# Four graph layers on one core: node types carried by the first layer's gathers, a two-block sort table advanced on TensorE, x + relu(b) on GpSimd

**Trace summary.** How to read it: one execution, slowest core, us unless ns; L and a number is a source line. 1 busy time by engine, 2 the same in 40 slices (tenths; PEclk the granted TensorE clock), 3 DMA queues, 4 the chain that set the end, 5 groups by cost and what they waited for, 6 DMA issues and landing times. The chain is left out here.

```text
span 4947.5 us, 79951 instructions
## 1 busy us (share of the span) xinstructions
PE 3743.5 (76%) x14561; PEld 1987.6 (40%) x14561; DVE 3767.0 (76%) x13713; ACT 2384.2 (48%) x5150; POOL 3311.4 (67%) x3225
## 2 busy tenths in 40 slices
PE   2357777688888878888886999999999994566664
PEld 0012222355555534444443444444444442333333
DVE  6778888666666578888885999999999994665554
ACT  0001111355555456666663555555555554555554
POOL 5767777677777766666665456566565646777776
PEclk9998888798999978888887999999999996666656
DMA  0014444455555544444554122222222221222221
GB/s 21 0 43 113 111 112 112 118 159 157 157 160 161 144 126 139 145 142 144 147 149 99 54 67 64 64 75 68 70 73 68 77 58 35 47 48 47 48 48 34
DMA packets 682550, 458.37 MB, mean 93 GB/s; under 512 B 163970, under 2 KB 603784, under 8 KB 682474
## 3 DMA queue, kind: packets, MB, share of 16 engines
q1 hardware_dynamic: 316074, 174.97, 13.8%
q0 software_dynamic: 102400, 151.49, 11.2%
q10 hardware_dynamic: 264000, 131.10, 8.8%
HBM read 279.77 MB, written 197.02 MB: 96 GB/s over the span
## 5 line engine op out<-in xcount | busy, mean ns | idle before, releaser
L444 POOL DMA_INDIRECT mem_x<-row,sidx x600 | 630.2, 1050 | 561.6 <-DVE row L670 348.9
L438 POOL DMA_INDIRECT xs<-mem_x,gidx x600 | 626.4, 1044 | 322.2 <-issue 190.1
L438 POOL DMA_INDIRECT xd<-mem_x,gidx x600 | 611.4, 1019 | 183.0 <-issue 176.0
L412 POOL DMA_INDIRECT arena<-in_ntype,arena x400 | 405.9, 1015 | 171.4 <-issue 92.2
L444 POOL DMA_INDIRECT out_x<-row,sidx x400 | 407.9, 1020 | 139.7 <-issue 121.0
L1053 ACT ACTIVATE arena<-bank 128x512 f32<-128x512 f32 (+1 forms) x300 | 199.5, 665 | 509.4 <-PE bank L1518 193.3
L1048 ACT ACTIVATE arena<-arena 128x128 f32<-128x128 f32 x800 | 329.4, 482 | 182.5 <-DVE arena L498 180.1
L1048 ACT ACTIVATE hs<-xs,nb,rs 128x128 f32<-128x128 f32 x800 | 328.6, 481 | 152.6 <-DVE nb L498 145.8
L1361 PE MATMUL bank<-arena,ident 128*128 128x512 f32 x400 | 271.4, 766 | 166.0 <-ACT arena L1048 165.7
L835 DVE SCALAR_TENSOR_TENSOR arena<-arena,bank 128x512 f32<-128x512 f32 (+1 forms) x600 | 371.9, 670 | 15.7 <-PE bank L1412 8.6
L1255 PE MATMUL bank<-ident,hs 128*128 128x128 f32 x800 | 166.3, 343 | 233.0 <-ACT hs L1048 232.6
(11 more groups left out here) (228 smaller groups left out, 9876.9 us busy)
## 6 DMA issues: line engine op xcount, KB each, us to landing
mem_x<-arena ACTq DMA_DIRECT2D x300, 256.0 KB
arena<-in_x SPq DMA_DIRECT2D x200, 256.0 KB
kb<-in_keys SPq DMA_DIRECT2D x150, 256.5 KB
mem_x2n<-arena ACTq DMA_DIRECT2D x100, 256.0 KB
arena<-mem_x2n SPq DMA_DIRECT2D x100, 256.0 KB
out_x<-arena ACTq DMA_DIRECT2D x100, 256.0 KB
arena<-mem_edge_kinds SPq DMA_DIRECT2D x100, 256.0 KB, 3.5
arena<-in_skeys SPq DMA_DIRECT2D x200, 64.0 KB, 2.9
```

The source lines that it names most:

```text
L412: pool.indirect_dma_start(out=tyi[:, m, k:k + 1], out_offset=None, in_=ntype, in_offset=bass.IndirectOffsetOnAxis(ap=recs[:, m, k:k + 1], ...
L438: pool.indirect_dma_start(out=dst[:, t, :], out_offset=None, in_=table, in_offset=bass.IndirectOffsetOnAxis(ap=index[:, t:t + 1], axis=0), ...
L444: pool.indirect_dma_start(out=table, out_offset=bass.IndirectOffsetOnAxis(ap=sidx[:, b, t:t + 1], axis=0), in_=row[:, b, t, :], in_offset= ...
```

**Timings so far.**

| | before |
|---|---|
| median of 3 runs | 4948.15 us |
| span of the profiled execution | 4947.5 us |
| PE busy | 3743.5 us (76%) |
| DVE (VectorE) busy | 3767.0 us (76%) |
| ACT (ScalarE) busy | 2384.2 us (48%) |
| POOL (GpSimd) busy | 3311.4 us (67%) |
| DMA | 458.37 MB, mean 93 GB/s |

**Reference program.**

```python
h = relu(layernorm(x)); x = x + relu(segment_sum(h[src], dst) @ W + b)                       # layer 0
h = relu(layernorm(x)); x = x + h @ Wres + bres + relu((h + segment_sum(h[src], dst)) @ W1 + b1) @ W2 + b2
h = relu(layernorm(x)); x = x + typed_attention(h, src, dst, node_type, edge_type)           # layer 2
h = relu(layernorm(x)); x = x + edge_attention(h, edges=(src, dst))                          # layer 3, target is src
```

**Modification.** The sort index is split at 256 instead of 128: the low part has 256 columns, the high part HIB = 200. The table is kept as two blocks of 128 rows x 200 columns, side by side, 400 columns in all. In the placing loop TensorE now adds the tile's histogram and the old table (through the identity) in one bank, and ScalarE copies the sum back to SBUF in one of two buffers; VectorE no longer adds. The pick reads 200 columns, positions are formed for two tiles at once. The type gathers are gone from both loops: the node type lies in a 129th column of a widened copy of x, `xt` (132 columns), layer 0 gathers from it, and ScalarE takes the type column out of every group; the transposes of all types stand behind layer 0. x + relu(b) is one GpSimd addition per group of 512 nodes, half of the groups ahead of the scatter loop and one in every fourth tile of it; loads and stores of these groups are issued by SyncE.

```diff
+XW = D + 4
+LOB = 256
-    NHI = max(NP // P, P)
+    HIB = NP // LOB
+    CHUNKS = LOB // P
+    NHI = CHUNKS * HIB
# SyncE
+            for t in range(4):
+                sort_keys(t)
+            for j in range(NGN // 2):
+                move_p(j)
+            for t in range(NT):
+                if t + 4 < NT:
+                    sort_keys(t + 4)
+                if t % 4 == 1:
+                    move_p(NGN // 2 + t // 4)
# GpSimd
-            pipeline(pool, NT // 4, [(0, 0, source_types), (1, 0, source_types)])
-                gather_types(m, 1)
-            pipeline(pool, NT // 4, [(0, 0, sort_scatter), (1, 0, sort_scatter)])
+            def sum_p(j):
+                pool.wait_ge(p_in[j % 4], 16 * (j // 4) + 16)
+                freed(pool, p_out[j % 4], 16 * (j // 4))
+                nc.gpsimd.tensor_tensor(out=yn[:, j % 4], in0=xn[:, j % 4], in1=relu_b0, op=ALU.add).then_inc(p_sum, 1)
+            for j in range(NGN // 2):
+                sum_p(j)
+            for t in range(NT):
+                if t % 4 == 1:
+                    sum_p(NGN // 2 + t // 4)
+                if t % 2 == 0:
+                    pool.wait_ge(R["pos"], t // 2 + 1)
+                    pool.sem_inc(pool_turn, 1)
+                pool.indirect_dma_start(out=rec, out_offset=bass.IndirectOffsetOnAxis(ap=posi[:, t % 4:t % 4 + 1], axis=0),
+                                        in_=ends[:, t, :], in_offset=None).then_inc(R["scat"][t % 4], 16)
-            edge_stage("l0", x, [x1], 2)
+            edge_stage("l0", xt, [x1], 2)
# VectorE, both loops
-                nc.vector.tensor_scalar(OL[:, b, :], cnt[:, 0:P], lo[:, bass.ds(t, 1)], None, ALU.is_equal)
-                nc.vector.tensor_scalar(OH[:, b, :], cnt[:], hi[:, bass.ds(t, 1)], None, ALU.is_equal)\
+                nc.vector.tensor_scalar(OL[:, b, :], cnt[:], lo[:, bass.ds(t, 1)], None, ALU.is_equal)
+                nc.vector.tensor_scalar(OH[:, b, :], cnt[:, 0:HIB], hi[:, bass.ds(t, 1)], None, ALU.is_equal)\
# VectorE, placing
-                freed(dve, R["tile"], t - 1)
+                freed(dve, R["run"], t - 1)
-            def place_add(i, m):
-                nc.vector.tensor_tensor(out=table[:], in0=table[:], in1=bank[:, 4 + m % 2, 0:NHI], op=ALU.add)\
-                  .then_inc(R["tab"], 1)
+            def place_row(i, m):
                 t = node(i, m)
                 dve.wait_ge(R["look"], t + 1)
+                nc.vector.scalar_tensor_tensor(
+                    out=pick[:], in0=cnt[:, 0:HIB], scalar=hi[:, bass.ds(t, 1)], in1=bank[:, 6 + m % 2, 0:HIB],
+                    op0=ALU.is_equal, op1=ALU.mult, accum_out=pos0[:, m:m + 1]).then_inc(R["pick"], 1)
+            def place_pair(i, b):
+                dve.wait_ge(R["pick"], 4 * i + 2 * b + 2)
+                for m in range(2 * b, 2 * b + 2):
+                    freed(dve, R["scat"][m], 16 * i)
+                nc.vector.scalar_tensor_tensor(out=posi[:, 2 * b:2 * b + 2], in0=pos0[:, 2 * b:2 * b + 2], scalar=1.0,
+                                               in1=rank[:, 2 * b:2 * b + 2], op0=ALU.add, op1=ALU.add).then_inc(R["pos"], 1)
-            pipeline(dve, NT // 4, [(c, lag, work) for c in range(2) for lag, work in
-                                    ((0, place_hots), (0, place_rank), (1, place_add), (1, place_row),
-                                     (4, target_types))], own)
+            pipeline(dve, NT // 4, [(0, 0, place_hots), (0, 1, place_row), (None, 1, place_pair), (0, 0, place_rank),
+                                    (1, 0, place_hots), (1, 1, place_row), (1, 0, place_rank)], own)
# ScalarE, placing
+            def place_running(i, m):
+                t = node(i, m)
+                act.wait_ge(R["run"], t + 1)
+                freed(act, R["look"], t)
+                nc.scalar.activation(running[:, 1 - m % 2, :], bank[:, 4 + m % 2, 0:NHI], ACT.Copy).then_inc(R["copy"], 1)
+            pipeline(act, NT // 4, [(0, 0, place_turned), (0, 0, place_running), (1, 0, place_turned), (1, 0, place_running)])
# ScalarE, layer 0
+                    if l == "l0":
+                        act.wait_ge(*S["src"][b].count(16 * T * (i + 1)))
+                        for n, rows_ in ((0, xs), (NT, xd)):
+                            nc.scalar.activation(tycol[:, bass.ds(at(i, b) * T + n, T)],
+                                                 rows_[:, b, :, D:D + 1].rearrange("p t a -> p (t a)").bitcast(I32), ACT.Copy)
# TensorE
+            def add_tile(n, m, first, last):
+                for c in range(CHUNKS):
+                    ins = nc.tensor.matmul(bank[:, n, c * HIB:(c + 1) * HIB], OL[:, m % 2, c * P:(c + 1) * P], OH[:, m % 2, :],
+                                           start=first and c == 0, stop=last and c == CHUNKS - 1)
+                return ins
+            def place_turn(i, m):
                 t = node(i, m)
                 pe.wait_ge(R["one"], t + 1 + NT)
                 freed(pe, R["oltc"], t)
+                for c in range(CHUNKS):
+                    last = nc.tensor.matmul(bank[:, 3, c * P:(c + 1) * P], OL[:, m % 2, c * P:(c + 1) * P], identb[:],
+                                            start=True, stop=True)
+                last.then_inc(R["olt"], 1)
+            def place_add(i, m):
+                t = node(i, m)
+                freed(pe, R["copy"], t)
+                add_tile(4 + m % 2, m, True, False)
+                pe.wait_ge(R["copy"], t + 1)
+                nc.tensor.matmul(bank[:, 4 + m % 2, 0:NHI], ident[:], running[:, m % 2, :], start=False, stop=True)\
+                  .then_inc(R["run"], 1)
             def place_look(i, m):
                 t = node(i, m)
                 pe.wait_ge(R["oltc"], t + 1)
+                freed(pe, R["pick"], t - 1)
+                for c in range(CHUNKS):
+                    last = nc.tensor.matmul(bank[:, 6 + m % 2, 0:HIB], OLT[:, m % 2, c, :],
+                                            running[:, m % 2, c * HIB:(c + 1) * HIB], start=(c == 0), stop=(c == CHUNKS - 1))
+                last.then_inc(R["look"], 1)
-            pipeline(pe, NT // 4, [(c, lag, work) for c in range(2) for lag, work in ((1, place_look), (0, place_tile))]
-                     + [(None, 0, rows_p)])
+            pipeline(pe, NT // 4, [(c, lag, work) for c in range(2)
+                                   for lag, work in ((0, place_turn), (0, place_add), (1, place_look))])
```

More of the change, by code:

```diff
@@ L90, in pipeline, with gnn @@
     turns(eng, n, turn, own)
-def gnn(nc, NP, EP, edge_ends, x, eidx, keys, skeys, etypes, ntype, w, scratch, out):
+def gnn(nc, NP, EP, edge_ends, x, xt, eidx, keys, skeys, etypes, ntype, w, scratch, out):
     NGN, NGE = NP // G, EP // G
     NT = EP // P
-    NHI = max(NP // P, P)
+    HIB = NP // LOB
+    CHUNKS = LOB // P
+    NHI = CHUNKS * HIB
     HALF = NGE // 2
@@ L137, in gnn @@
         idx_all = sb("idx_all", [P, NGE * 12], I32)
-        xs = sb("xs", [P, 2, T, D]); xd = sb("xd", [P, 2, T, D])
+        xs = sb("xs", [P, 2, T, XW]); xd = sb("xd", [P, 2, T, XW])
         gidx = sb("gidx", [P, 2, 8], I32); sidx = sb("sidx", [P, 2, T], I32)
@@ L179, in gnn @@
         lo = view([P, NT]); hi = view([P, NT]); digit = view([P, NT], I32); keyf = view([P, NT])
-        cnt_i = view([P, NHI], I32); cnt = view([P, NHI])
+        cnt_i = view([P, LOB], I32); cnt = view([P, LOB])
         below = view([P, P])
         above = view([P, P])
-        OL = view([P, 2, P // 2]).bitcast(BF16); OH = view([P, 2, NHI // 2]).bitcast(BF16); OLT = view([P, 2, P])
+        OL = view([P, 2, LOB // 2]).bitcast(BF16); OH = view([P, 2, HIB // 2]).bitcast(BF16)
+        OLT = view([P, 2, CHUNKS, P])
         table = view([P, NHI]); incl = view([P, NHI]); onesn = view([P, NHI])
+        running = view([P, 2, NHI])
         offs = view([P, 1]); skb = view([P, 4, P], I32)
-        pick = view([P, NHI]); pickr = view([P, P])
+        pick = view([P, HIB]); pickr = view([P, P])
         pos0 = view([P, 4]); rank = view([P, 4])
-        posi = view([P, 4], I32); recs = view([P, 4, 2], I32)
+        posi = view([P, 4], I32)
         sentinel = sb("sentinel", [1, 2], I32)
-        tyi = view([P, 4, 2], I32)
         TYC = -(-2 * NT // P) * P
@@ L228, in gnn @@
         prep = {n: sem("prep_" + n) for n in ("pri", "t", "copy", "wsc")}
-        p_in, p_out, p_sum, p_copy = pair("p_in"), pair("p_out"), sem("p_sum"), sem("p_copy")
+        p_in, p_out = ([sem(f"p_{n}_{m}") for m in range(4)] for n in ("in", "out"))
+        p_sum = sem("p_sum")
         singles, pairs = {}, {}
@@ L263, in gnn @@
                         {"src": four, "dst": four, "scat": four, "rec": 48 * HALF})
-        R = {n: sem("r_" + n) for n in ("digits", "one", "hist", "rowsum", "offs", "olt", "oltc", "look",
-                                         "tile", "tab", "pos", "sent", "tycol", "tyturn", "tyrow", "tyout")}
-        R.update({n: [sem(f"r_{n}_{m}") for m in range(4)] for n in ("keys", "scat", "types")})
```

(144 more changed lines are left out.)

**Predicted.** VectorE was taken to bound counting and placing before the change, and a closed loop of TensorE and VectorE to bound placing after it. 4948 - 100 + 320, less a little float32 overlap, gave 5160 us, range 5030 to 5310.

**Outcome.** Run time went up by 3.4%.

After the change the median of 4 runs is 5111.55 us (5103.03 to 5124.95), beside 4946.57 us (4 runs) for the kernel before: a ratio of 1.0337 (95% interval 1.0316 to 1.0357). The change makes the kernel 165 us slower. The profiled execution after it has a span of 5117.9 us.

A forecast was written before the change was run, and what follows sets the result against it.

The forecast's parts named there:

- closed loop in the placing loop: Placing loop: TensorE and VectorE alternate and their times add, 4.6 us a tile, 920 us instead of 600, 320 us lost.
- Counting without type gathers: Counting loop: without two small VectorE copies and the type gather, 0.8 us a tile instead of 1.31, 100 us saved.
- VectorE leg of 2.0 us: Placing loop: row 0.42, rank 0.34, one-hots 0.72, plus accumulator reads, half a pair and waits, about 2.0 us a tile.
- TensorE leg of 2.6 us: Placing loop: bf16 products about 0.5 us, then 800 float32 columns at 2.1 us, together 2.6 us a tile.
- 1.08 us for 400 float32 columns: Placing loop, TensorE: pace taken from 216.2/200 us, giving 2.1 us for 800 float32 columns.
- fit into GpSimd's gaps: Before layer 0: the x + relu(b) rows leave TensorE, where they were not bounding, and fit into GpSimd's gaps.
- strongest case against itself: Placing loop: matmuls pipeline, legs 1.5 us TensorE and 1.7 VectorE, placing 640 us, time about 4890 us; chance of faster 0.09.
- a few us at most: Layer 0: gather count stays and rows are only slightly wider, costing a few us at most.

**Why the prediction was right.**

**The main cause.** The forecast was slower, 5160 us with a range of 5030 to 5310; 5111.55 us was measured, against 4946.57 before. The cause is the one it named, a closed loop in the placing loop. TensorE turned the one-hot of tile t, added the table for t, and only then looked up tile t-1. VectorE did the pick of t-1, which needs that lookup, ahead of the rank of t and the one-hots of t+1, which TensorE needs next. So each engine waited out the other's leg, that is, the other's share of the tile. A tile went from 2.97 to 4.30 us, 265 us over the loop. With TensorE's order alone changed, the lookup of t-1 first, and every instruction kept, a tile took 2.28 us and the kernel 4717.39 us, 4.6% faster than before the change.

**What the change saved.** Counting without type gathers was forecast at 0.8 us a tile and 100 us saved; placing began 91 us earlier. That the term came out so near is in part luck. Without GpSimd's additions of relu(b), which the forecast took to cost nothing, placing began 135 us earlier than before the change; the additions held up VectorE's one-hots and took 44 us of it back.

**The size of the loop.** The forecast was 4.6 us a tile, from a VectorE leg of 2.0 us and a TensorE leg of 2.6 us; measured were 4.30 us. In it TensorE waited 1.9 us for VectorE and VectorE 2.6 us for TensorE, hand-overs counted twice. TensorE's leg was no fixed size: VectorE waited 1.93 us for it at a granted clock of 0.97 and 3.23 us at 0.57. The forecast took 1.08 us for 400 float32 columns, a mean over both levels in the kernel before, and so landed between the two. It had no term for the clock of its own, and the clock of the loop fell from 0.88 to 0.77. That a mean from the kernel before fitted is luck. Five float32 products a tile whose result nobody reads, put into TensorE's gap, held the clock at 1.00; the same loop then took 3.66 us a tile and the kernel 4994.58 us, below the range that was forecast. So 0.64 us of the 4.30 go with the low clock, and not with the order's waits alone. How much of the 1.33 us added to the 2.97 us of before is the clock, no run shows, as the kernel before did not run at the full clock either. (Those 2.97 us were read as 3.0, from 50 ScalarE instructions in 100 us; the row shows 52.)

The Trainium skill ("TensorE: Matmul & The Clock Gate", Part 1) says that the array's clock is throttled by default and that activity releases it. The trace agrees in direction: in placing the clock was 0.71 to 0.80 in windows of 100 us, and 1.00 when products filled the gap.

**GpSimd's part.** The forecast let x + relu(b) fit into GpSimd's gaps at no cost. That step was wrong by about 65 us: with the addition left out, x being copied from DRAM to DRAM instead, the kernel took 5046.34 us. An addition takes 1.28 us, and a one-hot of VectorE that met one took 1.32 us instead of 0.31; both one-hots and the rank were 52 us shorter in all without additions. GpSimd had the time, but its additions held VectorE up.

The Trainium skill ("SBUF — State Buffer", section "Who interferes with whom") says that VectorE's `tensor_scalar` in its two-port modes and a GpSimd instruction lock each other out for a whole instruction. The trace agrees as far as it goes: the one-hots are `tensor_scalar` instructions, and one that began 0.09 us behind an addition ended 0.12 us behind its end. In which mode they ran, it does not show.

**The way to the other side.** The forecast's strongest case against itself was that the products pipeline so well that the legs shrink to 1.5 us for TensorE and 1.7 for VectorE, for 4890 us. TensorE's leg was 1.93 us even at nearly full clock. About that time came out only when VectorE's rank was moved ahead of its pick: 4891.49 us, with the clock back at 1.00 and 3.16 us a tile.

**Layer 0.** Its gathers of 132 in place of 128 columns were called a few us at most. From the first gather to the end the kernel took 4029 us, 4025 before, a difference well within the spread of its runs (5103.03 to 5124.95 us).

**What to carry to other kernels.**

Before counting what a change takes off a busy engine, write down both engines' instruction orders and follow one item round: where A's result for t-1 stands behind A's work for t, and B's work for t+1 behind its use of that result, the legs add instead of overlapping. In a profile this shows as two engines whose busy shares add up to nearly 100% (here 57% and 33%) and whose idle times name each other. The cure can be an order and no work at all: here one line, TensorE's lookup of t-1 put first, and 394 us.

**What the runs showed of the hardware that was not expected.**

Adding products to TensorE made the kernel faster: about 1.3 us of float32 products a tile in its gap brought the granted clock from between 0.71 and 0.80 up to 1.00 and took 117 us off. The same rise came with a shorter tile: with VectorE's rank put ahead of its pick (3.16 us a tile in place of 4.30) TensorE was busy 58% of the time, as after the change (57%), yet the granted clock stood at 1.00 in place of 0.76.

A GpSimd addition of 128x512 float32, 1.28 us, stretched a VectorE one-hot that began just behind it from 0.31 to 1.32 us. What such additions cost depends on where they fall: the 50 ahead of the placing loop took 44 us, most of them beside the counting loop, in which VectorE was busy 91% of the time; the 50 in the placing loop, in which it was busy 33%, added 7 us to its instructions.
